# Expert weights moved into the memory of the attention's rings; reciprocal spread of eight steps, context ring of twelve

## The edit

The spread buffer holds 8 steps in place of 4, and the ring of contexts 12 in place of 8. The waits for a free place move back by as many steps. The expert weights have no memory of their own any more: they take the upper half of the spread buffer and the last third of the context ring. Their loads are issued when all contexts and denominators are done, and their split into a high and a low half runs on GpSimd after its last step of the attention. The load of the last four batches of x (`load_x(2)`), which stood in the sync queue behind the first batch's splits, is issued where the weight loads were.

```diff
--- before.py
+++ after.py
@@ -52,7 +52,7 @@
     STACKS = 8
     GROUP = 4
     GROUPS = STEPS // GROUP
-    RING = 2 * GROUP
+    RING = 3 * GROUP
     DEPTH = 2
     LAG = GROUP + 5
     assert D == P and HEADS * DH == D and N == 1024 and HALF == 512 and KH == 2 and E == 8
@@ -85,10 +85,6 @@
         gate_raw = sb("gate_raw", [P, E], F32)
         gate_hi = sb("gate_hi", [P, E], F16)
         gate_lo = sb("gate_lo", [P, E], F16)
-        w1_hi = sb("w1_hi", [P, E, HID], F16)
-        w1_lo = sb("w1_lo", [P, E, HID], F16)
-        w2_hi = sb("w2_hi", [P, E, KH, P], F16)
-        w2_lo = sb("w2_lo", [P, E, KH, P], F16)
         b2_sb = sb("b2_sb", [E, P], F32)
         limit = sb("limit", [P, T, N], BF16)
 
@@ -98,7 +94,6 @@
         adj_raw = [x1[:, NB - 4 + t, :].bitcast(I32) for t in range(4)] + \
             [ctx_sb[:, 2 * t:2 * t + 2, :].rearrange("p r n -> p (r n)").bitcast(I32) for t in range(T - 4)]
 
-        w_raw = [x1[:, NB - 4 + 2 * i:NB - 2 + 2 * i, :].rearrange("p b n -> p (b n)") for i in range(2)]
         xn = sb("xn", [P, 3, T, P], F32)
         xT_hi = sb("xT_hi", [P, 2, HALF], F16)
         xT_lo = sb("xT_lo", [P, 2, HALF], F16)
@@ -115,7 +110,12 @@
         prob_buf = prob_ring[:, 2 * HEADS * HALF:4 * HEADS * HALF]
         mask20 = clip_buf.bitcast(BF16).rearrange("p (t k q) -> p t k q", t=T, k=T)
         rinv = sb("rinv", [P, HALF // 2], F32)
-        rspread = sb("rspread", [P, GROUP, HALF], F32)
+        rspread = sb("rspread", [P, 2 * GROUP, HALF], F32)
+        w1_hi, w1_lo = [rspread[:, GROUP + 2 * i:GROUP + 2 * i + 2, :].rearrange("p r n -> p (r n)").bitcast(F16)
+                        .rearrange("p (e h) -> p e h", e=E) for i in range(2)]
+        w2_hi, w2_lo = [ctx_sb[:, 2 * GROUP + 2 * i:2 * GROUP + 2 * i + 2, :].rearrange("p r n -> p (r n)").bitcast(F16)
+                        .rearrange("p (e k d) -> p e k d", e=E, k=KH) for i in range(2)]
+        w_raw = [clip_buf[:, E * HID * i:E * HID * (i + 1)] for i in range(2)]
         ctx_acc = sb("ctx_acc", [P, HALF], F32)
         ctxT = sb("ctxT", [P, 2, HALF], F32)
         vec_raw = ctxT[0:E * KH + 3, 0, 0:P]
@@ -131,7 +131,7 @@
         neg_half = sb("neg_half", [P, TH], F32)
         rstd2 = sb("rstd2", [P, 2, TH], F32)
 
-        hid = ctx_sb[:, :, :].rearrange("p (r k) n -> p r k n", k=KH)
+        hid = ctx_sb[:, 0:2 * GROUP, :].rearrange("p (r k) n -> p r k n", k=KH)
         acc = clip_buf[:, 0:2 * HALF].rearrange("p (r t d) -> p r t d", r=2, t=TH)
         hid_hi = prob_buf[:, 0:2 * KH * HALF].bitcast(F16).rearrange("p (r k n) -> p r k n", r=4, k=KH)
         hid_lo = prob_buf[:, 2 * KH * HALF:4 * KH * HALF].bitcast(F16).rearrange("p (r k n) -> p r k n", r=4, k=KH)
@@ -319,10 +319,7 @@
             sp.dma_start(b2_sb[:], b2).then_inc(rows_loaded, 16)
 
             sp.wait_ge(mask_made, T)
-            sp.dma_start(w_raw[0].rearrange("p (e h) -> p e h", e=E),
-                         W1.rearrange("e d h -> d e h")).then_inc(ffn_w_loaded, 16)
-            sp.dma_start(w_raw[1].rearrange("p (e k d) -> p e k d", e=E, k=KH),
-                         W2.rearrange("e (k p) d -> p e k d", p=P)).then_inc(ffn_w_loaded, 16)
+            load_x(2)
 
             def spread(b, i, pairs=range(GROUP // 2)):
 
@@ -331,16 +328,16 @@
                     sp.wait_ge(rinv_ready, G + 1)
 
 
-                    wait(sp, rspread_loaded[GROUP // 2 - 1], 16 * (G - 1))
                     sp.dma_start(den_dram[i % 2], rinv[:]).then_inc(rinv_stored, 16)
                     sp.wait_ge(rinv_stored, 16 * G + 16)
                 rows = den_dram[i % 2].rearrange("(h m i r) q -> h m i (r q)", h=HEADS, i=GROUP // 2, r=GROUP)
                 for j in pairs:
 
-                    wait(sp, chunk_added, GROUP * (G - 1) + 2 * j + 2)
-                    sp.dma_start(rspread[:, 2 * j:2 * j + 2, :],
+                    wait(sp, chunk_added, GROUP * (G - 2) + 2 * j + 2)
+                    at = GROUP * (i % 2) + 2 * j
+                    sp.dma_start(rspread[:, at:at + 2, :],
                                  rows[:, 0, j:j + 1, :].to_broadcast([HEADS, DH, 2 * HALF])
-                                 ).then_inc(rspread_loaded[j], 16)
+                                 ).then_inc(rspread_loaded[at // 2], 16)
 
             def body(b, par=None):
                 par = b % 2 if par is None else par
@@ -348,15 +345,18 @@
                 if not first:
                     spread(b - 1, GROUPS - 1)
                 spread(b, 0)
-                if first:
-
-                    sp.wait_ge(ffn_step, 6)
-                    load_x(2)
                 spread(b, 1)
                 spread(b, 2)
 
             batches(body)
             spread(LAST, GROUPS - 1)
+
+            sp.wait_ge(ctx_done, STEPS * NB)
+            sp.wait_ge(den_added, STEPS * NB)
+            sp.dma_start(w_raw[0].rearrange("p (e h) -> p e h", e=E),
+                         W1.rearrange("e d h -> d e h")).then_inc(ffn_w_loaded, 16)
+            sp.dma_start(w_raw[1].rearrange("p (e k d) -> p e k d", e=E, k=KH),
+                         W2.rearrange("e (k p) d -> p e k d", p=P)).then_inc(ffn_w_loaded, 16)
 
             def store(b, half):
 
@@ -400,8 +400,8 @@
                 g, k, half = STEPS * b + s, s % T, s // T
                 n = 2 * b + half
                 pool.wait_ge(ctx_copied, g + 1)
-                pool.wait_ge(rspread_loaded[s % GROUP // 2], 16 * (GROUPS * b + s // GROUP + 1))
-                fresh, by = ctx_sb[:, s % RING, :], rspread[:, s % GROUP, :]
+                pool.wait_ge(rspread_loaded[s % (2 * GROUP) // 2], 16 * (GROUPS // 2 * b + s // (2 * GROUP) + 1))
+                fresh, by = ctx_sb[:, g % RING, :], rspread[:, s % (2 * GROUP), :]
                 if k == 0:
 
                     wait(pool, chunk_added, g)
@@ -478,12 +478,6 @@
                         post_final(b - 1, 0)
                     if s == 9 and not last:
                         add_beta(b + 1)
-                    if s == 0 and first:
-                        split_ffn(0, w1_hi[:, :, :].rearrange("p e h -> p (e h)"),
-                                  w1_lo[:, :, :].rearrange("p e h -> p (e h)"))
-                    if s == 4 and first:
-                        split_ffn(1, w2_hi[:, :, :, :].rearrange("p e k d -> p (e k d)"),
-                                  w2_lo[:, :, :, :].rearrange("p e k d -> p (e k d)"))
 
             batches(body)
             for s in range(STEPS - LAG, STEPS):
@@ -498,6 +492,8 @@
                     post_final(LAST, 0)
             post_root(2 * LAST + 1)
             post_final(LAST, 1)
+            split_ffn(0, w1_hi.rearrange("p e h -> p (e h)"), w1_lo.rearrange("p e h -> p (e h)"))
+            split_ffn(1, w2_hi.rearrange("p e k d -> p (e k d)"), w2_lo.rearrange("p e k d -> p (e k d)"))
 
 
             def hid_low(c, u):
@@ -594,7 +590,7 @@
                 act.wait_ge(ctx_done, g + 1)
 
                 wait(act, chunk_added, g - RING + 1)
-                act.activation(ctx_sb[:, s % RING, :], sum_ps[:, s % 2, :], ACT.Copy).then_inc(ctx_copied, 1)
+                act.activation(ctx_sb[:, g % RING, :], sum_ps[:, s % 2, :], ACT.Copy).then_inc(ctx_copied, 1)
 
             act.wait_ge(w_split, 5)
             prep_xn(0, range(T))
@@ -1325,7 +1321,6 @@
             pe.wait_ge(ctx_copied, STEPS * NB)
             pe.wait_ge(clip_done, 2 * STEPS * NB)
             pe.wait_ge(gate_step, 3)
-            pe.wait_ge(ffn_step, 6)
             def turn_rows(b):
                 x2T(b, 0)
                 x2T(b, 1)
@@ -1351,6 +1346,7 @@
             pe.wait_ge(gate_dve, GATE_OPS + 1)
 
             pe.wait_ge(res_ready, 2 * NB)
+            pe.wait_ge(ffn_step, 6)
             hidden(0, 0)
             hidden(0, 1)
             turn_cw(0, 0)
```

## The program it belongs to

```python
def gnn(x, adj):                        # x is layer-normed first
    q, k, v = heads(x @ Wq.T + bq), heads(x @ Wk.T + bk), heads(x @ Wv.T + bv)
    s = clip(einsum("bhnd,bhjcd->bhnjc", q, chunks(k)) / sqrt(32), -10, 10)
    s = where(adj == 0, -10, s)         # chunks of 128 keys
    attn = softmax(s, axis=-1)          # within one chunk
    ctx = einsum("bhnjc,bhjcd->bhnd", attn, chunks(v))
    return layernorm(ctx @ Wo.T + bo + x) * gamma + beta

x = x + gnn(layernorm(x), adj)
# ffn(layernorm(x)): 8 experts, all computed, weighted by the top two of softmax(x @ gate_w + gate_b)
out = sum over e of cw[:, e] * (gelu(xf @ W1[e] + b1[e]) @ W2[e] + b2[e])
x = x + out
```

## Baseline

| what | before |
|---|---|
| median of 3 runs | 1158.88 us |
| the profiled execution, its own time | 1162.74 us |
| its span | 1160.9 us |
| PE busy | 921.1 us (79%) |
| DVE busy | 773.1 us (67%) |
| POOL busy | 713.5 us (61%) |
| ACT busy | 613.8 us (53%) |
| DMA in the chain that ended last | 31% |
| POOL in that chain | 28% |

### Profiler output for the unedited kernel

One profiled execution on the slowest core, in us unless ns is written; L12 is line 12 of the kernel. 1 busy time (PEld: TensorE's weight loads), 2 busy tenths in 40 slices (PEclk: granted clock), 3 DMA queues, 4 the chain that ended last, 5 costly groups with the idle time before them and its releaser, 6 DMA issues.

```text
span 1160.9 us, 23125 instructions
## 1 busy us (share of the span) xinstructions
PE 921.1 (79%) x8456; PEld 450.0 (39%) x8456; DVE 773.1 (67%) x1763; ACT 613.8 (53%) x948; POOL 713.5 (61%) x637
## 2 busy tenths in 40 slices
PE   4582797997877969879689407199999899899997
PEld 2221132231222313212222106056666666666665
DVE  5563897776765838758577386866666566566665
ACT  4561586756747658477566415154444344444443
POOL 2512455666656666667476860057787677777776
PEclk9595899898988979989899755589999999999999
DMA  8544426243262432433522210000000000000000
GB/s 283 132 95 103 106 84 145 73 130 99 84 139 75 130 102 79 120 100 97 134 66 76 77 42 1 0 2 11 19 11 11 12 10 11 21 10 11 10 11 20
DMA packets 42375, 79.59 MB, mean 69 GB/s; under 512 B 3196, under 2 KB 18455, under 8 KB 42263
## 3 DMA queue, kind: packets, MB, share of 16 engines
q1 hardware_dynamic: 28438, 52.92, 14.8%
q10 hardware_dynamic: 13824, 25.17, 9.3%
HBM read 61.30 MB, written 16.78 MB: 67 GB/s over the span
## 4 chain that ended last, share of the span: by engine, by line
DMA 31%; POOL 28%; issue 15%; PE 14%; DVE 9%; ACT 2%; POOLq 1%; ACTq 1%; SPq 1%; DVEq 0%
DMA rspread<-den_dram 14%; POOL prob_ring L507 14%; DMA den_dram<-rinv 9%; POOL ctx_sb L411 5%; POOL ctx_acc L416 4%; DMA x<-in_x 3%; DMA kstack<-qk_dram 2%; PE score_ps L1123 2%; DMA qk_dram<-qk_lo 2%; PE sum_ps L1137 2%; PE side_ps L1150 1%; POOL ctxT L416 1%; POOL x L442 1%; PE sum_ps L1319 1%; DVE limit L946 1%
## 5 line engine op out<-in xcount | busy, mean ns | idle before, releaser
L822 DVE SCALAR_TENSOR_TENSOR prob_ring<-score_ps,limit 128x1024 f32<-128x1024 f32 x256 | 305.7, 1212 | 123.2 <-PE score_ps L1123 122.6
L507 POOL TENSOR_TENSOR prob_ring<-ctx_sb,prob_ring 128x512 f16<-128x512 f32 x256 | 305.5, 1213 | 118.2 <-DVE prob_ring L1013 118.2
L621 ACT ACTIVATE prob_ring<-prob_ring 128x1024 f32<-128x1024 f32 x256 | 262.7, 1052 | 127.3 <-DVE prob_ring L822 97.3
L696 ACT ACTIVATE ctx_sb<-score_ps,vec 128x512 f32<-128x512 f32 x256 | 166.9, 684 | 171.4 <-PE score_ps L1085 171.4
L411 POOL TENSOR_TENSOR ctx_sb<-ctx_sb,rspread 128x512 f32<-128x512 f32 x112 | 142.9, 1276 | 157.4 <-DMA rspread<-den_dram 145.2
L1023 DVE SCALAR_TENSOR_TENSOR prob_ring<-sum_ps,cw_s,prob_ring 128x128 f32<-128x128 f32 x512 | 144.1, 344 | 136.7 <-PE sum_ps L1321 136.7
L1123 PE MATMUL score_ps<-qstack,kstack 128*128 128x512 f16 x512 | 168.4, 414 | 74.4 <-DVE prob_ring L822 38.1
L1319 PE MATMUL sum_ps<-w_hi,prob_ring 128*128 128x128 f16 x1024 | 180.3, 221 | 14.4 <-POOL prob_ring L507 12.3
L1320 PE MATMUL sum_ps<-w_lo,prob_ring 128*128 128x128 f16 x1024 | 179.5, 220 | 0.0
L1321 PE MATMUL sum_ps<-w_hi,prob_ring 128*128 128x128 f16 x1024 | 179.4, 220 | 0.0
L1137 PE MATMUL sum_ps<-prob_ring,v_sb 128*32 128x512 f32 x1024 | 152.0, 668 | 31.9 <-ACT ctx_sb L597 31.9
(11 more groups left out here) (138 smaller groups left out, 1001.8 us busy)
## 6 DMA issues: line engine op xcount, KB each, us to landing
rspread<-den_dram SPq DMA_DIRECT2D x64, 512.0 KB
qstack<-qk_dram ACTq DMA_DIRECT2D x32, 256.0 KB, 7.9
kstack<-qk_dram ACTq DMA_DIRECT2D x32, 256.0 KB, 6.8
qk_dram<-qk_hi ACTq DMA_DIRECT2D x16, 256.0 KB, 5.0
qk_dram<-qk_lo ACTq DMA_DIRECT2D x16, 256.0 KB, 9.9
den_dram<-rinv SPq DMA_DIRECT2D x32, 128.0 KB, 8.4
out_x<-prob_ring SPq DMA_DIRECT2D x16, 256.0 KB, 2.3
x<-in_adj SPq DMA_DIRECT2D x4, 512.0 KB, 7.7
```

Of the source, the lines that this page charges most:

```text
L507: pool.tensor_tensor(hid_lo[:, u % 4, k, :], hid[:, u % 4, k, :], hid_hi[:, u % 4, k, :], ALU.subtract).then_inc(hid_lo_ready, 1)
L621: act.activation(probs[:, s % 4, 2 * u:2 * u + 2, :], probs[:, s % 4, 2 * u:2 * u + 2, :], ACT.Exp, scale=1.0 / SCORE).then_inc(exp_done, 1)
L696: act.activation(hid[:, u % 4, k, :], score_ps[:, 2 * (u % 2) + k, :], ACT.Gelu, bias=vec[:, KH * u + k:KH * u + k + 1], scale=1.0 / WSCAL ...
L822: dve.scalar_tensor_tensor(out=probs[:, s % 4, 2 * u:2 * u + 2, :], in0=score_ps[:, 2 * u:2 * u + 2, :], scalar=-LIMIT * SCORE, in1=limit[ ...
```

## Measured

Faster: a run takes 4.5% less time than it did.

The changed kernel takes 1105.88 us (median of 4 runs, 1102.21 to 1110.74), against 1157.7 us for the kernel before (1155.97 to 1162.4 in the same comparison). The ratio is 0.955, with a 95% interval of 0.950 to 0.960. The prediction said 1096 us, range 1076 to 1126.

The account below looks back on a forecast made before the run. A loop between GpSimd and the sync queue was taken to bound the attention, then the path of queries and keys. Gains of 34, 20, 10 and 3 us made 67 off 1158.9; with stretched stacked loads 1096 us, range 1076 to 1126.

Parts of the forecast that it names:

- the five batches: Attention, five batches: 68.6 us each in place of 75.5, which gives back 34 us.
- 4 us had been held back: Whole kernel: denser transfers should stretch the stacked loads a little, so 1096 us was taken despite 67 us of gains.
- The loop bound, and the change breaks it: Attention from the third batch: GpSimd and sync queue wait on each other, 75.5 us a batch; loads eight steps ahead end this.
- the ring of twelve: Attention: the ring of twelve holds the contexts while spread loads run eight steps ahead; no size of its own.
- The next bound is the way of queries and keys: Attention: next batch's projection, store, stacked load and first scores bind next, at 68.6 us a batch, read from the second batch.
- Its way to the other side: Attention: more spread loads in flight lengthen store and stacked load by 10 us or more; about 1170 us; chance of slower 0.03.
- The early load of x gives 20 us: First batch: the chain sits 32.7 us in the late load of x; stacked loads hide part, so 20 us gained.
- The last batch gives 10 us: Last batch: with no successor to load for, it runs near the engines' own pace, an estimated 10 us less.
- GpSimd's backlog at the end shrinks by 3 us: Start of the tail: norm statistics wait behind GpSimd's backlog, which shrinks, for 3 us more gain.
- Load and split of the weights fit beside VectorE's chain in the tail: Tail up to the experts: VectorE carries the chain, weight load and split fit beside it, so nothing is added.
- The experts' stage is untouched: Experts' stage at the end: claimed to be untouched by the change, with no gain or loss counted.

## Review

### Why the prediction was right, and which terms were off

The main cause of the 52 us (medians of 1157.7 and 1105.9 us) is the loop that the change opens. Before, a pair of reciprocals was loaded only after GpSimd had used the pair before it, the next group's store stood behind that load in the sync queue, and with a ring of eight contexts ScalarE then waited for GpSimd. With that one wait, the near wait, put back in the changed kernel it took 1130.8 us in place of 1105.9, so it alone is worth 25 of the 52 us, and four of its six middle batches went back to 74 to 75 us from 69 to 71. With the wait, the ring of eight and the late load of x all put back it took 1157.97 us, as the kernel before (ratio 1.001, 0.999 to 1.003).

The prediction took 63 us off and the medians lie 52 us apart. The terms below are read from two traces, the slowest execution of before and the fastest of after, which lie 60.5 us apart; so 9 of the 11 us that are missing stand in no term. That the terms come near their sum is in part luck: the time to the second batch, the last batch and the experts gave 8 us more than forecast, the five batches, the backlog and the tail 15 us less, and 4 us had been held back.

**The loop bound, and the change breaks it.** Right, as far as the wait goes. The prediction named its turns in the chain before (store of 8 us, spread load of 8 to 13 us, use) and a period of 75.5 us; five batches, the third to the seventh, took 75.2 us each in the trace before and 69.7 us after. Before, they ran at 71.4, 79.6, 75.3, 75.2 and 74.4 us, so the one period of 75.5 us met their mean and not each of them. The prediction also had the ring of twelve hold the contexts meanwhile. It isn't needed: with eight places in use, the far wait kept, the kernel took 1102.3 us (1100.7 to 1107.3), not distinguishable from 1105.9.

**The next bound is the way of queries and keys, at 68.6 us a batch.** Right as the chain has it: the batches of the changed kernel end with the store of the keys and then their stacked load of 14 to 17 us. The price was read from the one batch before the loop had filled up. The five batches gave 27 us in place of the 34 predicted: 5.5 us less since a batch takes 69.7 us and not 68.6, and 1.5 us less since the five took 75.2 us before, not 75.5. The prediction allowed 4 us for denser transfers. Its way to the other side, transfers stretched so far that the period stays above 75 us, did not come: no batch took more than 70.9 us. But this bound is not one wait. With TensorE's wait for the stacked load taken away the kernel took 1094.6 us, only 11 less, for other waits stepped in (65 and 25 us in all from 150 to 520 us): ScalarE's, at the place where its program waits for its own stores, and VectorE's for the store of reciprocals. Without those transfers altogether it took 1032.1 us, with batches of 57.3 us from the third on and no pause of TensorE from 183 to 460 us.

**The early load of x gives 20 us.** The second batch began 23.3 us earlier, but not by the load of x alone. Some 6 us belong to the weights, whose load and split left the first batch: with the wait, the ring and the late load of x all put back, it still began at 131.5 us in place of 137.6. With the load of x alone put back in its late place the kernel took 1119.65 us, so the early load is worth 14 us. It has a cost of its own: it runs beside the first batch's own stacked loads, of which the last took 14.4 us in place of 8.2, and the first clip comes 5.1 us later.

**The last batch gives 10 us.** It gave 11.4: its clips ran in 53.4 us in place of 64.8. It has no successor to load for, and with the near wait alone put back they took 62.5 us.

**GpSimd's backlog at the end shrinks by 3 us.** This step failed. From the last clip to the norm statistics it is 21.3 us before and 21.2 us after. GpSimd's program runs steps behind by its order, and within 1 us of the last clip both traces have it at the same place: after it come the same chunks of contexts, 2.7 us each, and the residuals of the batch before, from 646.1 to 668.2 us before and from 584.6 to 606.3 us after, with hardly a pause.

**Load and split of the weights fit beside VectorE's chain in the tail, so nothing was added.** This step failed. They end in time, 20.7 us before the first gelu, but the split isn't free beside VectorE: two comparisons of 128x448 took 6.74 us together, against 1.16 us before, and the tail from the norm statistics to the first gelu grew from 93.8 to 98.3 us. The GPSIMD Engine Reference of the Trainium skill (section Specifications) says that GpSimd's SBUF interfaces are shared with VectorE, with contention for VectorE's instructions with two SBUF inputs or in a two-port mode. The comparisons have two SBUF inputs, and the trace agrees: 6.74 us beside the split, 1.17 us when it was moved away. The move of the weights as a whole cost nothing, since the same load and split left the first batch: with all else put back its first clip came at 42.6 us, against 46.6 us before, and the kernel took 1157.97 us. With the split moved ahead of GpSimd's last residual the kernel took 1109.1 us (1102.8 to 1115.3), no gain: the comparisons were fast again, and VectorE's normalisations were held beside the split in their place.

**The experts' stage is untouched.** Its code is, and it took 395.7 us against 398.9. The difference lies within the scatter between executions: over the nine traces of this case the same stage took 395.7 to 402.2 us.

The gains undone one by one are 25 us (the wait), none (the ring) and 14 us (x), 39 together, where all three together are 52. The other 13 us are interplay. In the traces it shows in batches two to seven: 434.9 us with the near wait alone, 447.3 us with all three undone, where ScalarE waits for GpSimd again as before. This suggests that the ring of twelve is worth something only against the near wait, where it delays the stall; that it is worth nothing once the wait is gone is shown. No run had the near wait and the ring of eight without the late x, so how the interplay is shared is not shown.

### What to carry to other kernels

When buffers are refilled by a queue in program order, look for a load that waits for a consumer in front of a store that feeds the next group: one more group of buffers gives 5 us a batch here, and more places in the ring behind it nothing. Price the next bound from a stretch where the present one had not yet set in; that gave 68.6 us where 69.7 came. But before counting on removing the next bound, list the other waits on the same transfers: taking away the last one was worth 1.6 us a batch, while the engines alone would have allowed 12.

### What the runs showed of the hardware

- Beside large GpSimd operations, some of VectorE's operations within SBUF stand still for about as long as the GpSimd operation takes. Two comparisons took 6.74 us in place of 1.17. With the split in an earlier place, two tile normalisations of 128x128 took 5.94 us, where four took 1.11 us in the changed kernel with GpSimd idle. In the changed kernel VectorE's index searches on 128x8 ran on at 0.16 us each beside the split. The page SBUF — State Buffer of the Trainium skill (section SBUF: two separate sides) says that the port pair shared by the two engines is an exclusive lock, held by the first to start for its whole instruction. The changed kernel's trace agrees: GpSimd's operations end at 679.6 and 684.0 us, VectorE's two comparisons at 680.1 and 684.5 us.
- A store of 128 KB of reciprocals took 2.6 us in the median in the run without the stores and stacked loads of queries and keys, and 6.8 us in the changed kernel. In the run that only left out TensorE's wait for the stacked loads its median was 12.7 us, and two of them in a row took 15.3 and 18.1 us.
- TensorE's granted clock followed its pauses: 0.94 over 277 us of the changed kernel in which it was busy 85% of the time, and 1.00 over the same stretch of the run without those transfers, with no pause at all. The two levels show in the matmuls of the kernel before: after the pause for the stacked keys the first pair of scores took 1.03 us (1.2 GHz), where a pair inside a batch took 0.54 us (2.4 GHz).
